# Sorted projection: the third projection's leaf weights in eight pieces instead of two large transfers

**Profile.** One profiled execution on the slowest core, in us unless ns is written; L12 is line 12 of the kernel. 1 busy time (PEld: TensorE's weight loads), 2 busy tenths in 40 slices (PEclk: granted clock), 3 DMA queues, 4 the chain that ended last, 5 costly groups with the idle time before them and its releaser, 6 DMA issues. The chain is left out here.

```text
span 3145.7 us, 55346 instructions
## 1 busy us (share of the span) xinstructions
PE 2881.3 (92%) x20714; PEld 1752.4 (56%) x20714; DVE 2128.4 (68%) x3331; ACT 1796.1 (57%) x3503; POOL 779.1 (25%) x1337
## 2 busy tenths in 40 slices
PE   5778999998799999999999999999795678899999
PEld 2666888886643333333333333333253367688888
DVE  5434555445589999999999999998044444555544
ACT  3344443334338888888888888888543334433333
POOL 4542310001322222222222222211112544230000
PEclk8999999998869999999999999999897799999999
DMA  8786211104945544445555544442234588221100
GB/s 240 234 259 189 61 46 31 31 24 157 301 59 66 66 55 57 58 58 66 66 66 66 66 58 55 48 52 32 68 109 130 169 261 265 91 67 31 31 31 21
DMA packets 446941, 302.05 MB, mean 96 GB/s; under 512 B 170306, under 2 KB 421286, under 8 KB 446678
## 3 DMA queue, kind: packets, MB, share of 16 engines
q1 hardware_dynamic: 412758, 214.59, 35.0%
q0 software_dynamic: 33920, 83.93, 8.4%
HBM read 183.27 MB, written 118.78 MB: 96 GB/s over the span
## 5 line engine op out<-in xcount | busy, mean ns | idle before, releaser
L1496 DVE TENSOR_REDUCE mx_ha<-s_ps_ha 128x2 f32<-128x1024 f32 x1024 | 1244.6, 1223 | 78.0 <-PE s_ps_ha L1403 71.2
L1561 ACT ACTIVATE probs_ha<-s_ps_ha 128x512 f32<-128x512 f32 x2048 | 1108.8, 595 | 191.9 <-PE s_ps_ha L1414 57.5
L1403 PE MATMUL s_ps_ha<-ks_ha,qs_ha 48*128 48x512 f32 x2048 | 759.1, 454 | 13.8 <-POOL vs_ha L1369 8.8
L1414 PE MATMUL s_ps_ha<-qs_ha,ks_ha 50*128 50x512 f32 x2048 | 749.5, 446 | 0.9 <-ACT probs_ha L1561 0.2
L1425 PE MATMUL o_ps_ha<-probs_ha,vs_ha 128*32 128x256 f32 (+1 forms) x7936 | 646.7, 398 | 0.9 <-DVE oT_ha L1523 0.9
L1403 PEld LDWEIGHTS s_ps_ha<-ks_ha,qs_ha 48*128 48x128 f32 x2048 | 312.6, 190 | 445.5 <-DVE mx_ha L1496 372.5
L859 ACT ACTIVATE probsT_a<-pT_ps_a 128x512 fp32r<-128x512 f32 x256 | 146.4, 597 | 424.6 <-PE pT_ps_a L733 412.1
L1425 PEld LDWEIGHTS o_ps_ha<-probs_ha,vs_ha 128*32 128x32 f32 x7936 | 156.5, 108 | 359.6 <-issue 185.8
L1414 PEld LDWEIGHTS s_ps_ha<-qs_ha,ks_ha 50*128 50x128 f32 x2048 | 304.7, 185 | 33.0 <-ACT probs_ha L1561 32.6
L1354 POOL TENSOR_TENSOR onorm_ha<-oT_ha,rinv_ha 128x256 f32<-128x256 f32 x32 | 19.9, 621 | 986.6 <-DVE rinv_ha L1526 986.6
L776 DVE TENSOR_REDUCE nmax_a<-s_ps_a 128x1 f32<-128x2048 f32 x64 | 146.7, 2292 | 162.9 <-PE s_ps_a L722 161.3
(11 more groups left out here) (202 smaller groups left out, 3865.6 us busy)
## 6 DMA issues: line engine op xcount, KB each, us to landing
xs_p<-xs_d SPq DMA_DIRECT2D x282, 128.0 KB
ys_d<-y_p SPq DMA_DIRECT2D x66, 512.0 KB
qs_ha<-parts_d SPq DMA_DIRECT2D x192, 128.0 KB, 6.3
ks_ha<-parts_d SPq DMA_DIRECT2D x192, 128.0 KB, 6.9
parts_d<-parts_hp POOLq DMA_DIRECT2D x32, 512.0 KB, 7.6
leaf_w_p<-in_wa SPq DMA_DIRECT2D x6, 1048.0 KB
leaf_w_p<-in_wb SPq DMA_DIRECT2D x6, 1040.0 KB
xs_d<-y_p SPq DMA_DIRECT2D x6, 1024.0 KB
```

The costliest lines, as they stand in the source:

```text
L1403: nc.tensor.matmul(s1_ps[:, e % BANKS, :], qs[0:QKROWS, n % SLOTS, c, :], ks[0:QKROWS, n % SLOTS, g * 4:(g + 1) * 4, :].rearrange("p c t - ...
L1414: nc.tensor.matmul(out, ks[LOW:LOW + KR, n % SLOTS, c, :], qs[LOW:LOW + KR, n % SLOTS, g * 4:(g + 1) * 4, :].rearrange("p c t -> p (c t)") ...
L1496: nc.vector.reduce_max(mx[:, at:at + 2], s1_ps[:, e % BANKS:e % BANKS + 2, :], AX_X).then_inc(s1_free, 1)
L1561: nc.scalar.activation(probs[:, (n + c) % (LATE + 1), g * 512:(g + 1) * 512], s2_ps[:, turn % TURNS, :], ACT.Exp).then_inc(s2_free, 1)
```

**Old kernel.**

| what | value |
| --- | --- |
| median of 3 runs | 3145.23 us |
| span of the profiled execution | 3145.7 us |
| TensorE matmul busy | 2881.3 us (92%) |
| VectorE / ScalarE / GpSimd busy | 68% / 57% / 25% |
| L564, second layer, both passes | 89.9 to 2693.8 us, x564 |
| leaf weights, first layer (L196) | 6 transfers of 1048.0 KB |
| leaf weights, second layer (L197) | 6 transfers of 1040.0 KB |
| rows of one tile (L192) | 282 transfers of 128.0 KB |
| results of one full group (L202) | 66 transfers of 512.0 KB |

**Task.**

```python
def _fff(x, node_w, node_b, w1, b1, w2, b2):
    xf = x.reshape(-1, D)
    cur = jnp.zeros((N,), jnp.int32)
    for _ in range(DEPTH):                       # DEPTH = 4
        score = jnp.einsum('nd,nd->n', xf, node_w[cur]) + node_b[cur]
        cur = 2 * cur + 1 + (score >= 0).astype(jnp.int32)
    sel = jax.nn.one_hot(cur - N_NODES, N_LEAVES, dtype=xf.dtype)
    hidden = jax.nn.relu(jnp.einsum('nd,ldh->lnh', xf, w1) + b1[:, None, :]) * sel.T[:, :, None]
    return jnp.einsum('lnh,lho->no', hidden, w2) + sel @ b2

q, k, v = _fff(x, *q_weights), _fff(x, *k_weights), _fff(x, *v_weights)
attn = softmax(einsum('bqd,bkd->bqk', q, k) / sqrt(256))
return einsum('bqk,bkd->bqd', attn, v)

x = x + 0.5 * ffn(layernorm(x))
x = x + attention_block(layernorm(x))            # 16 heads, with a relative bias
x = x + 0.5 * ffn(layernorm(x))
```

**Change tried.** The two large transfers behind group 11's store are replaced by eight pairs of small ones, one pair behind the store of each of the groups 11 to 18. A pair carries two of the 16 leaves, about 131 and 130 KB. The readers of the third projection's weights wait for a count of 16 transfers instead of 2. The loads of the other two projections stay as they were.

```diff
+        PIECES = 8
+        LEAF_LOADS = [32, 32, 32 * PIECES]
...
-            def load_leaves(i):
+            def load_leaves(i, some):
                 leaves = leaf_w[:, i % 2].rearrange("p (l k) -> p l k", k=LW)
-                sp.dma_start(leaves[:, :, 0:LA], w["wa"][ORDER[i]]).then_inc(leaf_w_in[i], 16)
-                sp.dma_start(leaves[0:W1C, :, LA:LW], w["wb"][ORDER[i]]).then_inc(leaf_w_in[i], 16)
+                sp.dma_start(leaves[:, some, 0:LA], w["wa"][ORDER[i]][:, some, :]).then_inc(leaf_w_in[i], 16)
+                sp.dma_start(leaves[0:W1C, some, LA:LW], w["wb"][ORDER[i]][:, some, :]).then_inc(leaf_w_in[i], 16)
...
             for i in range(2):
-                load_leaves(i)
+                load_leaves(i, slice(0, LEAVES))
...
                     store(g)
-                    if g == PER_F - 1:
-                        load_leaves(2)
+                    piece = g - (PER_F - 1)
+                    if piece in range(PIECES):
+                        load_leaves(2, slice(piece * LEAVES // PIECES, (piece + 1) * LEAVES // PIECES))
...
-                    dve.wait_ge(leaf_w_in[n // SEG], 32)
+                    dve.wait_ge(leaf_w_in[n // SEG], LEAF_LOADS[n // SEG])
...
-                    pe.wait_ge(leaf_w_in[n // SEG], 32)
+                    pe.wait_ge(leaf_w_in[n // SEG], LEAF_LOADS[n // SEG])
```

**Predicted.** TensorE's path was taken to set the end. From 3145 us, 24 us of pauses and slow matmuls came off and 4 us of waits were added: 3125 us, between 3118 and 3136.

**Effect.** New time over old: 0.9959, so close to no change.

The changed kernel took 3132.6 us (median of 4 runs, 3128.26 to 3133.87) against 3143.94 us for the kernel before (4 runs). The ratio is 0.9959, with a 95% interval of 0.9944 to 0.9974: 8 to 18 us faster. Repeated later with more runs it was 3124.2 us against 3139.56 us, a ratio of 0.9951 (0.9938 to 0.9965).

A forecast was written before the change was run, and what follows sets the result against it.

The forecast's parts named there:

- Main cause: Behind the two large leaf transfers, 2.1 MB fill the DMA engines; TensorE stands still 8.62 us, in the second pass 9.04 us.
- The clock behind the pause: In the 7 us behind each pause the clock is 0.50, so 3.1 us more are lost in each pass.
- No pause long enough to lower the clock: In the changed kernel, the short waits left in each pass would include none long enough to lower the clock.
- The full price of the load: Both passes' pauses and slow matmuls, on TensorE's path: 8.62 + 9.04 + 2 x 3.1 = 23.9 us.
- Everything that SyncE issues later queues behind their 2.1 MB: From about 160 us, SyncE's later issues queue behind the two large leaf transfers while TensorE waits 8.62 us for rows.
- The wait that is left: With the pieces, 1 to 3 us of short waits left in each pass, entered as 4 us in the sum.
- I expect the three row buffers to hide most of that: Over the eight groups, the row buffers hide most of the 1.3 MB, or 4.4 us, that pile up slowly.
- The rate of the DMA engines: Full at 295 GB/s against the rows' 273: 0.8 MB spare in about 38 us, so 1.3 MB, or 4.4 us, pile up.
- SyncE's room to issue: SyncE was issuing 2.69 us from 192.04 to 196.13 us; two small transfers should take about 1.2 us, so they fit.

**Why the prediction was right or wrong.**

The prediction was 3125 us, 20 us faster, within 3118 to 3136 us. The measurement was 3132.6 us, 11.3 us faster than before, and 15.4 us faster when repeated. Direction, size of the removed cost and range held; the gain was put too high, and the reason given for the pause was only part of it.

- **Main cause, right.** In each of its two passes the kernel before threw 2.1 MB of leaf weights onto DMA engines that rows, scatters and stores alone keep busy for 0.85 of the time. The engines were full for 14 us, at 295 GB/s, and TensorE stood still for 8.62 us in the first pass and 9.04 us in the second. In eight pieces, one behind each of eight groups, the load leaves one TensorE wait for rows, of 0.64 us. With the same sixteen small transfers issued all at once the pauses came back, 6.29 and 5.91 us, and the gain by the medians was 2.1 us (0 to 8 us by the interval): in the main it is the spreading that pays, not the size of the transfers.
- **The clock behind the pause, right; that it would not fall again, not always.** The prediction added 3.1 us for each pass, for 7 us at a granted clock of 0.50, the 1.2 GHz level. With the pieces the clock stays at 1.00 in that stretch. TensorE's busy time in the two loops, which holds the slow matmuls, fell by 4.7 us, against 6.2 us expected. "No pause long enough to lower the clock" held in the first trace; in the second pass of the repeat the clock was 0.50 for some 3 us behind a 2.58 us wait of VectorE for a store, of which 1.44 us reached TensorE. The Trainium skill (TensorE: Matmul & The Clock Gate, What's actually happening) says that the granted clock follows how busy the engine has been of late; the traces agree, with 0.50 behind the pauses of 6 to 9 us and, with the load cut into two pairs, also behind two idle times of 1.76 and 1.87 us that followed each other closely.
- **The full price of the load, right.** The prediction counted 23.9 us for both passes. With the load left out altogether the kernel took 3116.65 us, 22.8 us less than before on that chip (16 to 31 us by the interval), and the traced loops were 22.9 us shorter. That the two agree to 0.1 us is luck: the traced run of before is one of the longest and is not from the same set of runs.
- **"Everything that SyncE issues later queues behind their 2.1 MB", true but not the cause.** In the kernel before, a store whose results were ready was issued 6 us late. With the two transfers on GpSimd's queue instead, it was issued at once, the rows were issued 0.3 us behind the block and not 4.7 us, and TensorE's waits for rows fell from 8.62 and 9.04 us to 3.23 and 1.91 us. Yet VectorE waited 8.68 us for that store, which took up to 15.65 us to leave, TensorE stood still for 4.50 us more, and the kernel took 3139.27 us against 3139.41 us. What the block fills is the set of DMA engines that all queues share. With the scatters, which use another queue, held back while the block passed, the pauses also shrank, to 6.84 and 5.97 us, though that kernel was 7.6 us slower. The forecast did not depend on this step: spreading the load relieves SyncE's queue and the DMA engines alike. That the incomplete reason did no harm to the number is luck.
- **The wait that is left, mis-sized: this is the step that put the gain too high.** The prediction left 4 us, "1 to 3 us of short waits left in each pass". By the two medians 23.9 - 11.3 = 12.6 us and 23.9 - 15.4 = 8.5 us are left. By the traced loops the changed kernel is 5.2 us longer than the one without the load, and 1.1 us when repeated, so the traces place only part of that remainder in the loops. The kernel without the load puts the remainder at 22.8 - 11.3 = 11.5 us or 22.8 - 15.4 = 7.4 us, against the 4 us. The rest cannot be told from scatter: the runs of one kernel on one chip spread over 16 us, and the interval of the first gain reaches from 8 to 18 us.
- **"I expect the three row buffers to hide most of that", half right.** They did: the rows came in time. The two result buffers were the narrow place instead. VectorE waited for stores 4.25 us in the first pass and 9.05 us in the second, and 8.06 and 6.01 us in the repeat, where before it had one wait of 10.76 and one of 11.24 us. Most of that seems not to have reached TensorE: in the repeat, with 14.1 us of such waits, the traced loops were 1.1 us longer than without the load, in single traces from two chips.
- **The rate of the DMA engines, too low.** The prediction took 295 GB/s as full and so 4.4 us of backlog. With the pieces the engines moved 298 to 312 GB/s at a busy share of 0.91 to 0.97, so there was more to spare than the prediction took. The kernel before shows it too: in the 5 us from 2560 us, ahead of the second pass's pause, its engines moved 317 GB/s at a share of 0.99.
- **SyncE's room to issue, a little too wide.** The prediction gave a pair of pieces 1.2 us; a pair took 1.0 to 2.0 us, and with the rows SyncE was issuing for most of the time while pieces were under way.

**What to carry to other kernels.**

A bulk load that is needed late should be spread over the steps in between when the DMA engines are already busy for most of the time with small loads and stores that somebody waits for. Here neither the same small transfers at one point (2.1 us gained) nor another issuing queue (0.1 us) did the same, because the load still filled the DMA engines that the rows and stores need. Removing the wait for one buffer gains nothing when the next one waits for the same engines. Count a pause of TensorE with the slow matmuls behind it, and check every buffer that the backlog can reach, the results' as well as the inputs'.

**What was not expected of the hardware.**

The DMA engines reached more than the "full" 295 GB/s of the trace before: 312 GB/s over 14 us with the pieces in flight. The share of busy time alone did not tell how much more could be moved.

The clock fell in the kernel with two pairs behind two idle times of only 1.76 and 1.87 us with four matmuls between them; four first-layer matmuls then took 1.09 us instead of 0.62 us. In the repeat of the changed kernel an idle time of 1.44 us was followed by a clock of 0.50.

Holding back scatters and making up for them later shortened the pauses by 1.8 and 3.1 us and still made the kernel 7.6 us slower. One stretch of 39 us held 212 matmuls where it had held 235, but the traced loops as a whole were no longer than before. The cause was left open.
